# Router logits with tokens on partitions, shared weights split in two halves, and another order of gathers on GpSimd

## What was changed

The logits are taken with x stationary, so that the result has tokens on partitions and goes straight from PSUM to the sigmoid; the conditioning's logits are added by one f32 matmul into the same PSUM region, for which they are computed first. The split of w1 and w3 is made in two halves by columns, and the first two shared units of a group use the first half only. In the steps of the second layer, the gather of the ffn rows is issued before the pairs of the combination.

```diff
@@ GpSimd, steps of the second layer
                 for s in range(HALVES * FT):
+                    if s + RING < HALVES * FT:
+                        gather(CT + s + RING)
                     for c in range(HT + RING, NT):
                         if SHARED_BEATS + s == max(beat_of[c - RING] + 1, SHARED_BEATS):
                             gather_pair(c)
-                    if s + RING < HALVES * FT:
-                        gather(CT + s + RING)
@@ TensorE
                 def route_logits(g):
                     pe.wait_ge(x_lo_done, g + 1)
-                    if g >= 2:
-                        pe.wait_ge(logT_copied, g - 1)
-                    o = bank[4 + g % 2][0:E, :]
-                    for kc in range(KC):
-                        xh, xl = xT_sb[:, g, 0, kc, :], xT_sb[:, g, 1, kc, :]
-                        MM(o, rW_hi[:, kc, :], xh, start=(kc == 0), stop=False)
-                        MM(o, rW_lo[:, kc, :], xh, start=False, stop=False)
-                        last = MM(o, rW_hi[:, kc, :], xl, start=False, stop=(kc == KC - 1))
-                    last.then_inc(logT_done, 1)
-
-                def pose_logits(g):
-                    ...
                     for u in range(GT):
-                        t = g * GT + u
-                        last = TR(bank[6][:, t * E:(t + 1) * E], logT[:, g % 2, u * P:(u + 1) * P],
-                                  cf[0:E, C_IDENT:C_IDENT + E])
-                    last.then_inc(log_posed, 1)
-
+                        t, tok = g * GT + u, slice(u * P, (u + 1) * P)
+                        o = bank[6][:, t * E:(t + 1) * E]
+                        MM(o, cf[0:BATCH, C_SEL:C_SEL + P], cond_logit[:, t, :], start=True, stop=False)
+                        for kc in range(KC):
+                            xh, xl = xT_sb[:, g, 0, kc, tok], xT_sb[:, g, 1, kc, tok]
+                            MM(o, xh, rW_hi[:, kc, :], start=False, stop=False)
+                            MM(o, xh, rW_lo[:, kc, :], start=False, stop=False)
+                            last = MM(o, xl, rW_hi[:, kc, :], start=False, stop=(kc == KC - 1))
+                    last.then_inc(log_done, 1)
+
+                cond_logits()
+                pe.wait_ge(consts_in, 16)
+                pe.wait_ge(cl_spread, 1)
                 for g in range(NG):
                     route_logits(g)
...
                     for j in range(SC):
+                        if g == 0 and j % 2 == 0:
+                            pe.wait_ge(shw_lo, 1 + j // 2)
                         shared_up(g, j)
@@ ScalarE
-                x_high(0)
-                x_high(1)
-                for g in range(2, NG):
-                    x_high(g)
-                    take_logT(g - 2)
-                take_logT(NG - 2)
+                for g in range(NG):
+                    x_high(g)
                 act.wait_ge(w13_in, 16)
-                nc.scalar.activation(f2(w13_hi), w13_f, ACT.Copy).then_inc(shw_hi, 1)
-                take_logT(NG - 1)
-                ...
+                w13_high(0)
                 act.wait_ge(ones_done, 2)
                 load_table(ACT.Sigmoid, 1)
-                act.wait_ge(z_ready, 1)
-                nc.scalar.activation(r_cond["score"], r_cond["sel"], ACT.Sigmoid).then_inc(s_ready, 1)
+                act.wait_ge(log_done, NG)
+                nc.scalar.activation(r_cond["score"].rearrange("p t e -> p (t e)"), bank[6][:, 0:NT * E],
+                                     ACT.Sigmoid).then_inc(s_ready, 1)
+                w13_high(1)
                 load_table(ACT.Silu, 2)
@@ VectorE
                 for g in range(NG):
                     x_low(g)
-                    if g == 5:
+                    if g == 1:
                         ...   # the conditioning's logits spread over the tiles
-                dve.wait_ge(shw_hi, 1)
-                TT(f2(w13_lo), w13_f, f2(w13_hi), ALU.subtract).then_inc(shw_lo, 1)
+                w13_low(0)
...
-                run(choose, 4)
+                run(choose, 2)
+                w13_low(1)
+                run(choose, 2)
```

More of the change, by code:

```diff
@@ L141, in program @@
         xstage = take([P, XS, KC, 512], F)
-        w13_f = take([P, 2 * KC * HS], F)
+        w13_in32 = take([P, KC, 2 * HS], F)
+        w13_f = f2(w13_in32)
+        w13_part = lambda w, i: w.rearrange("p k (m h n) -> p (k m) h n", m=2, h=2)[:, :, i, :]
         w2_f = take([P, SC * D], F)
@@ L145, in program @@
         take = room(W2f[:].rearrange("p a e n -> p (a e n)"))
-        logits = take([P, NT, E], F)
-        logT = take([E, 2, 512], F)
         cond_logit = take([BATCH, NT, E], F)
@@ L202, in program @@
         rw_split, x_hi_done, x_lo_done = sem("rw_split"), sem("x_hi_done"), sem("x_lo_done")
[L203 to L206, removed]
+        log_done, cl_done, cl_spread = sem("log_done"), sem("cl_done"), sem("cl_spread")
+        s_ready, shw_hi, shw_lo = map(sem, ("s_ready", "shw_hi", "shw_lo"))
         choice_ready, counted, onehot_ready, onehot_used, idx_ready = map(
@@ L313, in _ @@
                     else:
-                        sp.wait_ge(shw_lo, 1 + (e == E - 1))
+                        sp.wait_ge(shw_lo, 2 + (e == E - 1))
                     sp.dma_start(early_stage[:, e], wexp[:, e, 0:1024]).then_inc(we_in[e], 16)
@@ L507, in cond_logits @@
                     last.then_inc(cl_done, 1)
[L509 to L512, removed]
                 def norm_sums():
@@ L523, in route_logits @@
                     pe.wait_ge(x_lo_done, g + 1)
-                    if g >= 2:
-                        pe.wait_ge(logT_copied, g - 1)
-                    o = bank[4 + g % 2][0:E, :]
-                    for kc in range(KC):
-                        xh, xl = xT_sb[:, g, 0, kc, :], xT_sb[:, g, 1, kc, :]
-                        MM(o, rW_hi[:, kc, :], xh, start=(kc == 0), stop=False)
-                        MM(o, rW_lo[:, kc, :], xh, start=False, stop=False)
-                        last = MM(o, rW_hi[:, kc, :], xl, start=False, stop=(kc == KC - 1))
-                    last.then_inc(logT_done, 1)
-                def pose_logits(g):
-                    pe.wait_ge(logT_copied, g + 1)
-                    pe.sem_inc(pe_passed, 1)
-                    for u in range(GT):
-                        t = g * GT + u
-                        last = TR(bank[6][:, t * E:(t + 1) * E], logT[:, g % 2, u * P:(u + 1) * P],
-                                  cf[0:E, C_IDENT:C_IDENT + E])
-                    last.then_inc(log_posed, 1)
+                    for u in range(GT):
+                        t, tok = g * GT + u, slice(u * P, (u + 1) * P)
[10 more added lines that the diff above has]
+                pe.wait_ge(cl_spread, 1)
                 for g in range(NG):
                     route_logits(g)
[L545 to L553, removed]
                 def count_choices(r, turn, o):
@@ L599, in invert_cond @@
                     sum_codes(r_cond, i, bank[7], CT * (i // 4), i % 4 == 0, i % 4 == 3)
-                pe.wait_ge(shw_lo, 1)
                 for g in range(EARLY):
                     for j in range(SC):
+                        if g == 0 and j % 2 == 0:
+                            pe.wait_ge(shw_lo, 1 + j // 2)
                         shared_up(g, j)
@@ L613, in _ @@
                         if n in down_after:
-                            pe.wait_ge(shw_lo, 2)
+                            pe.wait_ge(shw_lo, 3)
                             shared_down(*down_after[n], 0)
@@ L889, in x_high @@
                     nc.scalar.activation(f2(xT_sb[:, g, 0]), f2(xstage[:, g % XS]), ACT.Copy).then_inc(x_hi_done, 1)
[L891 to L895, removed]
                 def cond_weights_high(n):
@@ L912, in weights_high, with w13_high @@
                                          ACT.Copy).then_inc(w_hi, 1)
-                x_high(0)
-                x_high(1)
-                for g in range(2, NG):
+                def w13_high(i):
+                    nc.scalar.activation(w13_part(w13_hi, i), w13_part(w13_in32, i), ACT.Copy).then_inc(shw_hi, 1)
+                for g in range(NG):
                     x_high(g)
-                    take_logT(g - 2)
-                take_logT(NG - 2)
                 act.wait_ge(w13_in, 16)
-                nc.scalar.activation(f2(w13_hi), w13_f, ACT.Copy).then_inc(shw_hi, 1)
-                take_logT(NG - 1)
-                act.wait_ge(log_posed, NG)
-                nc.scalar.activation(logits.rearrange("p t e -> p (t e)"), bank[6][:, 0:NT * E],
-                                     ACT.Copy).then_inc(log_copied, 1)
+                w13_high(0)
                 act.wait_ge(ones_done, 2)
                 load_table(ACT.Sigmoid, 1)
-                act.wait_ge(z_ready, 1)
-                nc.scalar.activation(r_cond["score"], r_cond["sel"], ACT.Sigmoid).then_inc(s_ready, 1)
+                act.wait_ge(log_done, NG)
+                nc.scalar.activation(r_cond["score"].rearrange("p t e -> p (t e)"), bank[6][:, 0:NT * E],
```

(14 more changed lines are left out.)

## The program it belongs to

```python
# x: 4096 tokens x 256; t: the sequence's conditioning vector, one for 64 tokens
shared = silu(x @ w1) * (x @ w3) @ w2                # w1, w3: 256 x 512
s      = sigmoid(concat([x, t]) @ router_W)          # router_W: 512 x 8 experts
top2   = top_k(s + router_bias, 2)
cond   = (shared + sum over the 2 experts of gate * W2e(gelu(W1e x))) / 3
# ffn layer: softmax router on cond, top 2 of 8 experts, relu, biases
x = x + ffn(cond)
x = x + L1_ffn(L1_cond(x, cond_1024))                # ternary weights
```

## Where the time went without the edit

| | |
|---|---|
| median of three runs | 757.58 us |
| the profiled execution's own time | 758.19 us |
| its span in the profile | 756.3 us |
| TensorE busy | 716.5 us (95%) |
| VectorE busy | 533.8 us (71%) |
| ScalarE busy | 420.6 us (56%) |
| GpSimd busy | 276.9 us (37%) |
| TensorE in the chain that ended last | 83% |
| mean granted TensorE clock | 0.986 |

### Its profile

One profiled execution on the slowest core, in us unless ns is written; L12 is line 12 of the kernel. 1 busy time (PEld: TensorE's weight loads), 2 busy tenths in 40 slices (PEclk: granted clock), 3 DMA queues, 4 the chain that ended last, 5 costly groups with the idle time before them and its releaser, 6 DMA issues.

```text
span 756.3 us, 19480 instructions
## 1 busy us (share of the span) xinstructions
PE 716.5 (95%) x6302; PEld 532.7 (70%) x6302; DVE 533.8 (71%) x1179; ACT 420.6 (56%) x908; POOL 276.9 (37%) x283
## 2 busy tenths in 40 slices
PE   4989999999999999878999999999999989999998
PEld 1446777777774566556777777776777768888886
DVE  3596977777764767754776875687776668888854
ACT  4754477777764566243455334433333377778864
POOL 0000455444532774056642322244455134444000
PEclk9999999999999999998999999999999999999999
DMA  8730046676642446055542222466765234555211
GB/s 291 261 122 1 22 154 223 196 223 194 196 120 63 144 141 246 1 169 173 155 141 91 78 72 84 127 161 167 191 169 136 80 105 126 151 142 150 80 44 49
DMA packets 74653, 102.94 MB, mean 136 GB/s; under 512 B 12128, under 2 KB 60576, under 8 KB 73920
## 3 DMA queue, kind: packets, MB, share of 16 engines
q1 hardware_dynamic: 60400, 64.66, 27.1%
q0 software_dynamic: 13296, 36.32, 17.5%
q10 hardware_dynamic: 864, 0.71, 0.3%
HBM read 69.47 MB, written 27.98 MB: 129 GB/s over the span
## 4 chain that ended last, share of the span: by engine, by line
PE 83%; DVE 8%; DMA 3%; ACT 3%; issue 2%; SPq 0%; POOL 0%; DVEq 0%; POOLq 0%; ACTq 0%
PE bank L686 8%; PE bank L670 7%; PE bank L704 6%; PE bank L671 6%; PE bank L672 6%; PE bank L706 6%; PE bank L705 6%; PE bank L839 4%; PE bank L840 4%; PE bank L855 3%; PE bank L854 3%; PE bank L798 3%; PE bank L649 2%; PE bank L579 2%; PE bank L580 2%; PE bank L581 2%
## 5 line engine op out<-in xcount | busy, mean ns | idle before, releaser
L445 POOL DMA_INDIRECT xg<-cond_out,gather_ffn x78 | 75.3, 965 | 155.4 <-PE bank L649 103.9
L445 POOL DMA_INDIRECT xg<-in_x,gather_cond x71 | 71.0, 1000 | 148.0 <-DVE gather_cond L1328 84.7
L997 ACT ACTIVATE hb_hi<-bank 128x512 f16<-128x512 f32 (+1 forms) x149 | 73.7, 494 | 77.5 <-PE bank L686 75.3
L472 POOL DMA_INDIRECT spare<-ffn_experts_out,slot_ffn x64 | 63.8, 997 | 75.0 <-DVE w_shared L1599 57.0
L1429 DVE TENSOR_TENSOR hs<-bank,xT_sb 128x512 f32<-128x512 f32 x78 | 53.9, 691 | 49.9 <-PE bank L672 43.3
L704 PE MATMUL bank<-W2f,hb_hi 128*128 x312 | 85.3, 274 | 0.2 <-DVE hb_lo L1438 0.2
L705 PE MATMUL bank<-W2f,hb_lo 128*128 x312 | 85.2, 273 | 0.0
L706 PE MATMUL bank<-W2f,hb_hi 128*128 x312 | 85.2, 273 | 0.0
L456 POOL DMA_INDIRECT We<-cond_experts_out,slot_cond x64 | 66.3, 1036 | 43.4 <-DMA cond_experts_out<-yo 18.8
L686 PE MATMUL bank<-cf,hs 128*128 128x128 f32 x454 | 76.3, 278 | 0.8 <-DVE hb_lo L1438 0.2
L686 PEld LDWEIGHTS bank<-cf,hs 128*128 128x128 f32 x454 | 53.6, 141 | 30.1 <-issue 14.8
(11 more groups left out here) (239 smaller groups left out, 1923.7 us busy)
## 6 DMA issues: line engine op xcount, KB each, us to landing
ffn_experts_out<-yo SPq DMA_DIRECT2D x78, 128.0 KB
cond_experts_out<-yo SPq DMA_DIRECT2D x71, 128.0 KB
spare<-in_wexp SPq DMA_DIRECT2D x16, 512.0 KB, 4.0
W1f<-in_xT SPq DMA_DIRECT2D x8, 512.0 KB, 8.4
W1f<-in_wexp SPq DMA_DIRECT2D x8, 512.0 KB, 6.0
cond_out<-We SPq DMA_DIRECT2D x32, 128.0 KB, 1.8
We<-norms SPq DMA_DIRECT2D x8, 512.0 KB, 5.9
spare<-in_x SPq DMA_DIRECT2D x32, 128.0 KB, 2.9
```

The lines of the kernel that those rows point to most:

```text
L445: pool.indirect_dma_start(out=to, out_offset=None, in_=src, in_offset=bass.IndirectOffsetOnAxis(ap=idx[:, t:t + 1], axis=0),).then_inc(x_i ...
```

## A guess before measuring

TensorE was taken as the bound from the first shared matmul, at 30.08 us, so its start counts. From 757.6 us, 4.5 for the start and 4.0 for the middle were subtracted: 749 us, range 743.5 to 756.5.

## On the chip

Change in run time: +0.56%.

The kernel after the change took 762.07 us (median of ten runs, 759.22 to 765.84) against 757.57 us for the kernel before (ten runs, 753.53 to 760.49): a ratio of 1.0056, 95% interval 1.0036 to 1.0075. It is slower by 0.56%, where 749 us was forecast, and lies outside the stated range.

A forecast was written before the change was run, and what follows sets the result against it.

The forecast's parts named there:

- the price of a group of logits: TensorE's logits before the shared matmuls: 24 small f16 and four f32 matmuls per group of x, 1.3 us at full rate.
- four slow microseconds: At the start of the logits TensorE runs at half rate for about four microseconds, 1.9 groups, then six groups of 1.3.
- The f16 term: In each group of logits, 24 small matmuls of 8 columns take 0.63 us at the fast rate.
- The f32 term: In each group of logits, four f32 matmuls of two instructions each take 0.7 us, priced by four in 0.41 us.
- the other side: Small matmuls never raise TensorE's clock: logits end at 34.2 us, kernel takes 762 us; slower was given 0.07.
- The objection: Logits at 2.6 us a group from 13.4 us, the middle's gain lost to the next gather's wait; 762 us.
- the middle: Second layer's ffn gathers go 5.25 us earlier, ahead of the pairs; 2 us of wait remains; gain about 4 us.
- the start: Before the first shared matmul, at 30.08 us: logits end near 25.5 us instead; gain 4.5 us.
- The weights' first half: First half of the shared weights ready near 23.1 us, after VectorE's x work ends near 21.6 us.

## Afterwards

### Why the prediction was wrong

**Where the kernel is slower.** The main cause is the f32 matmul of 8 columns that the change puts in front of every tile of 128 tokens, 32 in all. With one f32 matmul of 256 columns in their place, and everything else as after the change, the kernel took 754.09 us, 0.9937 of the time before, instead of 1.0056: they cost 9.0 us, give or take about 2. After the change a tile of logits took 0.78 us of TensorE, 32 of them 25 us, and the shared branch, from which on TensorE is the bound, started at 38.1 us instead of 30.1.

**The step that failed: the price of a group of logits.** The prediction put a group of four tiles at 1.3 us (0.63 us for the 24 small f16 matmuls and 0.7 us for the four f32 ones), and let the first 1.9 groups take four slow microseconds. The f16 term held: the six of a tile start within 0.15 us. The f32 term was taken from four f32 transposes in 0.41 us, with 8 rows and one instruction each, as 0.7 us for four matmuls of two instructions (twice 0.41 would be 0.8). Measured with the clock up, after TensorE had been kept busy ahead of the logits, one such matmul holds the next f16 one back by 0.32 us and a tile takes 0.55 us, 2.2 us a group; at half clock it is 0.53 us and a tile 0.78, 3.1 us a group. In a row, with nothing between them, they took 0.43 us each at half clock. With the added matmul in f16 the tile took 0.37 us.

The kernel before had a better row to price it by. It used the same selection as weights for one f32 matmul of 256 columns, at full clock. The weight loads (PEld) of the transposes and of that matmul are:

```profile
25.20 0.32 PEld L539 LDWEIGHTS bank<-cf,W2f 8*128 8x128 f32 x4 [0.43 <-issue]
25.54 0.29 PEld L511 LDWEIGHTS bank<-W2f,cf 64*128 64x128 f32 x2
```

A load for a transpose took 0.08 us and one of the selection's two 0.145 us; the two together, 0.29 us, are nearly the 0.32 us by which the small matmul held back the next one at full clock. Ahead of 8 columns the two loads took the same 0.29 us, in the run with TensorE kept busy first: the load does not shrink with the columns that follow it. Whether the 64 rows or the transpose's single instruction makes the difference was not tried.

The Trainium skill, "TensorE: Matmul & The Clock Gate", section "Weight-path perf modes — Fast Weight Load (FWL) and DoubleRow", says that the fast loading of weights is chosen by itself for 128 columns of any type but FP32. The traces agree as far as they go: an f16 weight load with 8 columns behind it came every 26 ns, and the f32 form took 0.43 us for its two at half clock.

**The clock: the other side, which was given too little.** The prediction let TensorE run at half rate for four microseconds of logits and then at full rate, as in the kernel before, where the logits were matmuls of 512 columns and went at a pitch of 0.43 us from 12.9 us and at 0.215 us from about 17.2 us. It named as its strongest objection that small matmuls may never bring the clock up, which would end the logits at 34.2 us, and gave slower than 0.5% a chance of 0.07. That is what happened to the clock: behind the logits the shared matmuls followed at 0.43 us until 40.6 us after the change, where 0.215 us is full rate. When the clock had been brought up ahead of the logits, it fell again after five tiles. Both errors together, 25 us in place of 12, are the 12.6 us by which the logits ended later than forecast. As an estimate, 32 tiles at the 0.55 us of the high clock would be 17.7 us, so the price is 5.6 us of the error and the clock 7.2. The clock costs this only through the f32 matmuls: the small f16 ones start every 26 ns at either level.

The objection also named 762 us, and 762.07 was measured, but that is luck. It had the logits 4.1 us later than the shared matmuls of before, with the same small price of f32 at half rate (0.35 us for each; 0.53 was measured), and no gain in the middle; measured were 8.5 us lost at the start and 4.2 us gained in the middle. Its 2.6 us a slow group also do not agree with the forecast's own 2.1 us (four microseconds for 1.9 groups), which moves the forecast by about 0.5 us and decides nothing.

The granted clock that the profile gives for this stretch of the kernel after is 1.00, and with it the low rate is invisible: it has to be read from the pitch of the matmuls. In the run that brought the clock up first, the granted figure fell to 0.50 for the same tiles at the same 0.78 us.

**The weights' first half: 1.7 us too early.** The prediction had VectorE's x work end near 21.6 us and the first half of the weights ready near 23.1 us. The first came true (22.1 us after the change). The second was 24.8 us, as ScalarE waited 1.66 us for the load of the weights, up to 22.5 us: without the copies of the logits the load itself is next in line. With the small f32 matmuls gone, this wait is what starts the shared branch, at 25.5 us.

**The middle: right in its sum, in part in its wait.** The prediction gave the new order of gathers 4 us: the long wait ahead of the fifth ffn tile goes, about 2 us of wait stand ahead of the sixth, and fewer matmuls run at half rate. Alone in the kernel before, the new order took it to 0.9946 of its time, 4.1 us less, with 2.11 us of wait instead of 5.85; put back to the old order in the kernel after, it went from 1.0056 to 1.0112, 4.2 us. In the kernel after itself the wait ahead of the sixth tile was 3.62 us, not 2, and the matmuls behind it fell to half rate from about 351.4 us on (granted clock 0.66 from 350 to 355 us); with the old order there the wait was 5.76 us and the clock 0.50.

**What the start would give without the f32 matmuls: not settled.** 4.5 us were forecast for it. With one wide f32 matmul the shared branch started at 25.5 us, against 30.1 us in the profile before and 28.9 us in that of the kernel before with only the gathers reordered, so 3.4 to 4.6 us earlier. But the kernel's ratio, 0.9937, lies within the interval of the reordered gathers alone (0.9926 to 0.9966, ratio 0.9946). Part is the clock: the first nine shared matmuls followed at 0.43 us, up to 29.3 us, 1.9 us lost, while those of the reordered kernel ran at 0.215 us from their start at 28.9. Of these two profiles, the one with the wide matmul is 2.1 us ahead at the first experts' transposes (86.3 against 88.4 us), and 0.2 us at the first ffn tile (323.7 against 323.9). Its granted clock was 0.91 from 300 to 320 us, by that figure about 1.8 us of them lost, where the other's was 1.00. Whether this dip comes with the change or with the execution was not tried.

### What to carry to other kernels

In these traces a matmul of 8 columns costs its weight load, so turning a product round so that the large operand is stationary is cheap in f16 and dear in f32: one f32 matmul of 256 columns ahead of all the sums did the work of 32 small ones in 1.1 us, where the 32 took 13.7 us even in a row. Price a small matmul by a row with the same type, instructions and stationary shape, and at both clock rates when it runs before TensorE's first dense stretch. When rows are gathered by one queue for several users, ask which request the bound engine needs next and put that first: that moved two lines of the program and gave 0.5%.

### What the runs showed of the hardware

- A busy TensorE can lose its clock. With 16 added matmuls of 512 columns ahead of the logits, from 8.0 to 14.5 us, it ran at half rate (a pitch of 0.43 us) up to about 13.9 us and then at full rate; in the stretch of f32 and f16 matmuls of 8 columns that followed, without a gap, the granted clock fell to 0.50 (1.2 of 2.4 GHz) between 17.2 and 17.4 us and stayed there to the end of the logits at 38.2 us.
- f16 matmuls of 8 columns, each with its own 128x128 weights, start every 26 ns, at half clock (13.8 to 38 us after the change) as at full clock (the second router of the kernel before, at 331 us). The Trainium skill, "TensorE: Matmul & The Clock Gate", section "Wait — 56ns, not 53.3ns?", gives about 25 ns as a floor between starts, however small the matmul; the traces agree with their 26 ns.
- The f32 form of a small matmul does follow the clock: 0.32 us at full and 0.53 us at half rate until the next f16 matmul starts.
- A wait of 2.11 us ahead of a tile left the following matmuls at full rate. Behind one of 3.62 us three more started at full rate, and then they fell to half. Behind one of 5.85 us they ran at half rate from the first, for over 4 us.
